# A group of four token tiles: the loop over the tiles moved inside the loop over the contraction steps

### What is the reference?

```python
# layer a: W is masked by 32x32 blocks
x = x + layernorm(layernorm(x) @ (W * elem_mask).T)
# layer b: h = layernorm(x); 28 experts, rank 8, the two best by h @ gate_W.T
base = h @ base_W.T
u    = einsum('nd,erd->ner', h, lora_A) * (gate_full * 2.0)[:, :, None]
x    = x + layernorm(base + einsum('ner,eor->no', u, lora_B))
```

### What does the change do?

For groups of four tiles the two inner loops change places: each half runs over k outside and over the four tiles inside, so that consecutive matmuls write four different banks. The waits for the four tokens and the four banks stand together ahead of half 0. In layer a the four completion signals (`c_mm`) come from the last four matmuls of half 1; in layer b the low-rank matmuls still follow tile by tile behind the loops. Groups of other sizes run as before.

```diff
--- before.py
+++ after.py
@@ -904,12 +904,30 @@
                         if last and gated:
                             turn_gated(*gated)
                             gated = None
+                        if len(tiles) == 4:
+                            if h == 0:
+                                for i, t in enumerate(tiles):
+                                    token_ready(kind, t)
+                                    wait_bank(pe, u + i)
+                            for k in range(k0, k1):
+                                for i, t in enumerate(tiles):
+                                    ins = pe.matmul(
+                                        bank(u + i)[:, 0:nw], lhsT(t, k),
+                                        w[:, (k - k0) * sw:(k - k0) * sw + nw],
+                                        start=(k == 0),
+                                        stop=(k == KC - 1 and not low))
+                                    if k == k1 - 1 and last and not low:
+                                        ins.then_inc(c_mm, 1)
+                            if not last and tiles[-1] == job.tiles[-1]:
+                                ins.then_inc(c_ra, 1)
                         for i, t in enumerate(tiles):
                             b = bank(u + i)
-                            if h == 0:
+                            if len(tiles) == 4 and not (last and low):
+                                continue
+                            if h == 0 and len(tiles) < 4:
                                 token_ready("a0" if job is JA[0] else kind, t)
                                 wait_bank(pe, u + i)
-                            for k in range(k0, k1):
+                            for k in range(k0, k1 if len(tiles) < 4 else k0):
                                 if (k == MEAN_INSIDE and job is JA[1]
                                         and follows[0] == "mn"):
                                     mean_product(follows[2][0], u + 1)
```

### Where does the old version spend its time?

How to read it: one execution, slowest core, us unless ns; L and a number is a source line. 1 busy time by engine, 2 the same in 40 slices (tenths; PEclk the granted TensorE clock), 3 DMA queues, 4 the chain that set the end, 5 groups by cost and what they waited for, 6 DMA issues and landing times.

```text
span 2008.4 us, 29682 instructions; the slowest of 8 cores (2003.8 to 2008.4 us)
## 1 busy us (share of the span) xinstructions
PE 1946.8 (97%) x11438; PEld 1037.9 (52%) x11438; DVE 867.5 (43%) x1582; ACT 518.7 (26%) x1305; POOL 91.7 (5%) x172
## 2 busy tenths in 40 slices
PE   3899999999999999999999999999999999999996
PEld 2789984444444444444744445444455444444442
DVE  3476357767854067873286462000004232100154
ACT  1223223243332122233212234222111111211243
POOL 3100010000000000000000000000000000000000
PEclk9999999999999999999999999999999999999998
DMA  9999997786785569979679996458339999936696
GB/s 154 168 171 171 171 172 135 127 145 109 132 143 102 122 180 219 245 187 207 118 195 215 227 239 142 74 90 149 58 60 225 222 243 246 231 75 149 100 293 226
DMA packets 86683, 333.00 MB, mean 166 GB/s; under 512 B 9744, under 2 KB 44560, under 8 KB 67984
## 3 DMA queue, kind: packets, MB, share of 16 engines
q0 software_dynamic: 24192, 167.47, 53.0%
q1 hardware_dynamic: 23184, 132.16, 21.2%
q10 hardware_dynamic: 39168, 31.47, 5.4%
HBM read 416.74 MB, written 81.79 MB: 248 GB/s over the span
## 4 chain that ended last, share of the span: by engine, by line
PE 95%; DMA 2%; DVE 1%; ACT 1%; issue 1%; another core or an unknown queue 0%; DVEq 0%; POOL 0%; ACTq 0%; POOLq 0%
PE ps L916 85%; PE ps L845 3%; PE ps L890 3%; PE ps L928 3%; PE ps L877 1%; DMA misc<-wt 1%; DMA ring<-bw 1%; ACT junk L951 0%; DVE xT L1190 0%; PE ps L822 0%; DVE ring L1129 0%; DVEq L549 0%; PE ps L803 0%; POOL xT L557 0%
## 5 line engine op out<-in xcount | busy, mean ns | idle before, releaser
L916 PE MATMUL ps<-ring,xT 128*128 128x512 bf16 (+1 forms) x7040 | 1439.6, 364 | 5.1 <-DVE ring L1129 3.8
L916 PEld LDWEIGHTS ps<-ring,xT 128*128 128x128 bf16 x7040 | 688.3, 98 | 723.5 <-issue 6.0
L1048 ACT ACTIVATE evs<-ps 128x512 bf16<-128x512 f32 (+1 forms) x272 | 148.4, 545 | 1222.9 <-PE ps L928 538.8
L916 PE MATMUL ps<-misc,xT 128*128 128x257 bf16 (+1 forms) x1024 | 172.0, 326 | 0.0
L1050 ACT ACTIVATE ps<-ps 128x512 f32<-128x512 f32 (+1 forms) x288 | 156.0, 542 | 0.0
L1314 DVE COPY sst<-ps 128x28 f32<-128x28 f32 x16 | 3.0, 186 | 328.6 <-PE ps L890 328.6
L916 PE MATMUL ps<-xT 128*128 128x512 bf16 x640 | 142.4, 379 | 0.0
L916 PEld LDWEIGHTS ps<-misc,xT 128*128 128x128 bf16 x1024 | 100.0, 98 | 67.0
L1201 DVE TENSOR_REDUCE junk<-misc 128x128 bf16<-128x2048 bf16 x32 | 116.9, 3665 | 28.9 <-ACT misc L964 28.8
L1129 DVE TENSOR_SCALAR ring<-ring,bm 128x512 bf16<-128x512 bf16 (+1 forms) x256 | 71.1, 357 | 125.8 <-DMA ring<-wtw 113.9
L1104 DVE TENSOR_REDUCE msum<-reg 128x2 f32<-128x2048 bf16 x45 | 102.5, 2281 | 51.5 <-DMA reg<-mk 51.5
(11 more groups left out here) (114 smaller groups left out, 892.0 us busy)
## 6 DMA issues: line engine op xcount, KB each, us to landing
ring<-bw POOLq DMA_DIRECT2D x25, 2048.0 KB, 20.3
misc<-x SPq DMA_DIRECT2D x64, 512.0 KB, 13.6
ring<-wtw POOLq DMA_DIRECT2D x15, 2048.0 KB, 20.0
reg<-mk POOLq DMA_DIRECT2D x48, 512.0 KB, 7.3
y<-misc SPq DMA_DIRECT2D x24, 1024.0 KB, 17.8
xT<-xp POOLq DMA_DIRECT2D x32, 512.0 KB, 83.1
xT<-stga SPq DMA_DIRECT2D x16, 1024.0 KB, 10.6
x1s<-xT SPq DMA_DIRECT2D x16, 1024.0 KB, 20.3
```

What stands on the lines that cost most here:

```text
L916: ins = pe.matmul(b[:, 0:ow], lhsT(t, k), w[:, (k - k0) * sw:(k - k0) * sw + ow], start=(k == 0), stop=(k == KC - 1 and not low))
L1048: sc.activation(out, p, AF.Copy, accum_out=acol[:, col:col + 1])
```

### How long did it take before?

| what | before |
|---|---|
| median of 3 runs | 2011.27 us |
| the profiled execution: its time, and span of the slowest core | 2009.94 us, 2008.4 us |
| mean granted TensorE clock, by core | 0.993 to 0.996 |
| PE busy, of the span | 1946.8 us (97%) |
| VectorE, ScalarE busy | 867.5 us (43%), 518.7 us (26%) |
| chain that ended last, share of PE L916 | 85% |
| PE's waits: longest sum, on the masked first weights at the start | 31.0 us, 2 times |
| ScalarE's eviction of one bank of transposes (L1008), mean | 1.034 us |

### Did it help?

New time over old: 1.0637, so slower.

The changed kernel takes 2139.62 us (median of 4 runs) against 2011.19 us before: a ratio of 1.0637, with a 95% interval of 1.0622 to 1.0651. The profiled execution has a span of 2137.1 us, 128.7 us more than before.

A forecast was written before the change was run, and what follows sets the result against it. PE was taken to bound the kernel; its added idle times of 29, 22, about 5 and 6, 5 and 10 us were summed to 77 us over the kernel before, giving 2088 us, range 2066 to 2110.

The forecast's parts named there:

- Nothing is gained from other banks: In a group's 128 matmuls, writing four banks in turn saves none of the possible 17 us, since the weight swap stays.
- the opposite way: ScalarE's and VectorE's releases cost PE almost nothing and the 2.6 ns come from rewriting one bank: 1994 us; faster 0.04.
- A group behind 32 transposes: PE idles until the fourth bank is empty: 4.9 us six times in layer a, 3.6 us six times in layer b.
- The two places with two transposed tiles: Where two transposed tiles stand, PE idle time adds about 5 and 6 us.
- the two behind the h pieces: The group needs at its start a bank it needed 10 us later: 5.2 us of waiting, twice, 10 us.
- The four single-bank pieces: At the four pieces that use one bank, PE loses 1.3 us each, 5 us together.
- Sum 77 us, nothing hidden: Over the whole kernel, all PE waits add 77 us in full, since PE is the end's path.
- The low end: For the whole kernel, 2066 us holds if the matmul pace gains.
- the high end: For the whole kernel, 2110 us holds if stores or VectorE's later sums delay ScalarE.

### Why the time grew by 128 us where 77 us were forecast

The main cause: with the loops turned, the four banks of a group are finished together, and the next group waits at its start for all four of its own. Wherever other work that takes banks stands between two groups, these are banks that ScalarE or VectorE has not released yet. PE idles 85.2 us in all, and each longer idle is followed by some microseconds at half clock, 37.5 us in all. Of the 128.7 us between the two profiled spans, 2.0 us came in the first 246 us, which the change doesn't touch, and the part behind PE's last matmuls was 0.7 us shorter; the remaining 4.7 us are the modelled ends of the matmuls ahead of the 30 waits, which count as busy (a group is listed with 27.79 us where the next starts after 27.62 us).

- *Nothing is gained from other banks; the 2.6 ns per matmul beyond 0.417 ns per column stay.* Right, and the opposite way, a gain of 17 us, did not come. With only the second half of each group's k steps turned, 64 matmuls took 13.82 us in the old order and 13.81 us in the turned one, in the same group. The Trainium skill ("TensorE: Matmul & The Clock Gate", section "Wait — 56ns, not 53.3ns?") tells of a fixed cost of about 2.5 ns for each matmul at the full clock; the trace agrees with some 2.5 ns (215.8 ns less 512 columns at 2.4 GHz), in one bank or in four.
- *A group behind 32 transposes waits 4.9 us in layer a and 3.6 us in layer b, twelve times, 51 us.* Nearly right: 28.8 us in the six of layer a (4.7 to 5.0 each), 24.9 us in the six of layer b (4.1 to 4.3 each, 0.5 us more than forecast). That 4.9 us fits so well is luck: in the first of these groups ScalarE began on the first bank 0.34 us before the transposes started and not 0.31 us behind, but then took 1.86 to 2.12 us for each bank and not 1.70. The two places with two transposed tiles gave 10.7 us for 11, the two behind the h pieces 10.4 us for 10.
- *The four single-bank pieces cost 1.3 us each, 5 us.* Too small: 9.8 us around them. ScalarE's squares are bunched too, so the first sum of squares came 3.8 us late, and a group that needs such a piece's own bank waited 3.0 us for VectorE's variances, which in VectorE's order stand behind sums of the mask and their loads.
- *Sum 77 us, nothing hidden.* This is the step that failed. It counted PE's idle time alone and took every matmul behind a wait at the full pace. The idle was nearly as forecast (85 us for 77), but the runs behind it were 1.3 to 2.9 us too long in 18 places, 37.5 us in all. Two runs show that the idle, not the order of the loops, does that: with extra matmuls in 14 of the waits of the changed kernel the groups started as late as without them but ran at full clock, and the kernel took 2108.76 us instead of 2139.62; and the old kernel with twelve added waits of 4.18 us took 79.6 us more, 50.2 us of waits and 25.8 us of longer runs.
- *The low end if the pace gains, the high end if stores or VectorE's sums delay ScalarE.* The range had no term for the clock; 2110 us was 30 us too low at its upper end.

That behind one tile of transposes both parts of the cause are needed was shown by turning one half alone. With the second half alone turned the banks still end together, but the next group asks for them 3.45 us apart: none of these twelve waits was left, and the kernel took 2032.86 us. With the first half alone turned the group asks for all at once, but the banks end apart: two of the twelve were left, 7.4 us, and it took 2037.71 us. Behind the h pieces asking at once is enough: there both waits stayed in that run, 11.2 us.

### What carries over to other kernels?

A loop order that doesn't change the number of matmuls can still change when their buffers are finished and when the next ones are asked for: look at what stands between two groups, count back as many buffers as there are in the round, and see whether they are released by then. When PE is the bound, price a wait as its length plus what the runs behind it lose at half clock; here that was about two fifths on top (37.5 us for 85.2). If a wait can't be avoided, ask for the buffers one by one, as late as each is needed.

### What did the runs show of the hardware?

PE's granted clock fell to 0.50, 1.2 GHz of 2.4, behind waits of 2.5 to 5.6 us, in the turned order and in the old one, and stayed there while PE was already busy again; the loss varied for the same idle (1.3, 2.3 and 2.9 us behind three waits of 4.71 us). Behind a single wait of 2.4 us (with the first half alone turned) or less, the runs kept the full pace. Four waits of 0.56, 1.24, 1.24 and 1.20 us with eight transposes between each were enough for a fall, though: in the changed kernel the first 2 us behind them ran at 0.50, and the run lost 1.4 us. The Trainium skill ("TensorE: Matmul & The Clock Gate", section "What's actually happening") says that the throttled clock is the default and that activity releases it; the traces agree, since every fall from 244 us on in the rows read here stands behind idle, and extra matmuls in the wait, whose results nobody uses, kept the clock at 1.00.

A store that took long cost nothing where the next group asked for its banks one by one: in the kernel before, ScalarE waited up to 9.9 us for a staging buffer, and PE waited for no bank from 244 us on. With the first half alone turned, ScalarE waited 9.83 us for one, and PE then 5.59 us for the bank.
